# Quadratic attention: the first half's keys folded into 136 virtual keys

## The chip, the cores and the metric

The kernel runs on one core of a Trainium2 chip. The metric is the device time of one execution in microseconds. In the profiles PE is TensorE (PEld its weight loads), DVE is VectorE, ACT is ScalarE, POOL is GpSimd and SP is SyncE, which here does nothing but issue DMAs.

## The reference

A decoder layer on four batches of 1024 tokens of width 256. After a layer norm come 16 heads of width 16 with a causal attention whose weight is the square of the score, without softmax. The reference runs it as a recurrence over chunks; written out it is

```python
A = jnp.einsum('bhcf,bhsf->bhcs', qi, ki) ** 2 * mask          # all keys s <= query c
o = (A @ v) / (A.sum(-1) + 1e-5)[..., None]
x = x + o @ Wo
```

Then an alignment step (per batch, a dynamic-programming "warp" over the distances between 77 context rows and 1024 tokens, with a backward pass that finds the cheapest path, whose result is added to x), and a feed-forward part with two butterfly-structured matrices and a GELU.

## The kernel before

The kernel writes one plan by hand, a list of small units (make_plan), and every engine walks through that list in the same order, doing its share of each unit and waiting on semaphores for the others. Nothing is reordered at run time, so the place of a unit in the plan is its place on each engine's queue.

Attention of a batch runs over steps (group g of four heads, half qc of the queries, tile kt of 128 keys): attention_steps lists 12 per group, 48 per batch. For qc = 0 there are four tiles with 512, 384, 256 and 128 queries (the causal rest), for qc = 1 eight tiles, the first four of them with all 512 queries. Queries and keys stand stacked in 96 rows as bf16 parts (QST, KST), so that one bf16 matmul gives fp32-like scores. A step is: scores on TensorE for two pairs of heads (line 1336), one square per pair on ScalarE into A (line 898), on the diagonal tiles a causal mask on GpSimd (line 805), and the products A x V1 of the four heads on TensorE (line 1353), each head in its own strip of 32 columns, so that the four run beside each other; as fp32 each is recorded as two passes, eight for a step. V1 has the values and a column of ones, whose sum is the denominator. After the last tile of a half, heads_out on VectorE (lines 989 to 999) transposes, divides and stores.

Before a batch's steps: norm, turns (TensorE transposes), qk (projection; ScalarE and VectorE split it into three bf16 parts in QP, lines 889 and 1195 to 1200), parts_out (SyncE stores QP to qk_dram in two pairs, line 628), stack_in (SyncE loads a group's stack from there, 12 DMAs, line 638), value. In the front SyncE does parts_out(0,0), stack_in(0,0), stack_in(0,1), parts_out(0,1), later_inputs (Wo, line 618, and the zero fill of dist, line 621), in that order; the first heads_out waits for the zero fill (s_zero).

Beside the steps the plan weaves other work: in batch 0 the weights' butterflies (chain, up, mix) and batch 1's projection, in batch 1 more of these and batch 2's projection, in batches 2 and 3 the first warp (64 forward and 64 backward rows on VectorE, lines 1032 to 1035 and 1090 to 1093), spread over the steps by balanced(), which gives each step VectorE units in proportion to its TensorE time. The second warp runs beside the feed-forward part. LEAD steps of batch 2 precede the first warp; its first row waits for the distances of batch 1 (unit dist(1,1), stored and loaded again, line 688).

```python
    return [(g, qc, kt) for g in range(NG) for qc in range(L // HALF) for kt in range((qc + 1) * HALF // P)]
```

Of the kernel before, what the change touches and what calls it, by code (L numbers as in the profile page):

```python
# [27 lines left out]
BF16 = mybir.dt.bfloat16  # L28
# [33 lines left out]
A_PAIRS = 5  # L62
FILL = 32 * T * CB // P
# [78 lines left out]
SIZE = dict(qk=17, value=17, wo=17, dist=30, turn_x=8, turn_s=8, turn_f=6, along=9, up=5, w1=5, down=9, chain=5, coef=9, context=2, order=2, w_exp=5,  # L142
# [3 lines left out]
VECTOR = dict(qk=18, wo=7, along=7, stats=8, variance=12, rstd=2, normal=8, forward=8, backward=8, moves=12, meet=65, half=0)  # L146
# [31 lines left out]
def make_plan():  # L178
# [24 lines left out]
    def steps_of(b):  # L203
# [17 lines left out]
    plan += flat([a, c, ("idle", 2)] for a, c in zip(side[4:], links)) + flat([a, c] for a, c in zip(values(0)[:3], links[4:])) + values(0)[3:] + wexp + both(0)  # L221
# [14 lines left out]
    fill = (w[:1] + links[1:2] + w[1:2] + links[2:3] + nx[:2] + links[3:4] + nx[2:4] + links[4:5] + v[2:3] + nx[4:5] + links[5:6] + v[3:]  # L236
            + nx[5:6] + links[6:] + w[2:3] + nx[6:] + p9[:1] + w[3:] + p9[1:] + ns0[:2] + turns(2)
            + two(qk(2)[:2], p8[:2]) + ns0[2:4] + two(qk(2)[2:4], p8[2:]) + ns0[4:5] + two(qk(2)[4:6], p7[:2]) + ns0[5:6] + qk(2)[6:] + ns0[6:]
            + p7[2:] + [("pause",)] * 2 + [("turn_s", 0, 0), ("turn_s", 0, 1), ("dist", 0, 0)] + down)
    steps, hb = steps_of(1), half_back(1, 0)  # L240
    plan += flat(spread(steps[:-8], fill, {**value_due(1), **wo_due(0)}))
    plan += flat(with_values(spread(steps[-8:-1], hb[:5] + [("turn_s", 0, 2), ("turn_s", 0, 3)] + hb[5:6] + [("pause",)] * 2 + [("dist", 0, 1)] + hb[6:]), 2))
    plan += both(2) + steps[-1]

    pairs_of = attention_steps()
    width = lambda n: min(HALF, (pairs_of[n][1] + 1) * HALF - pairs_of[n][2] * P)
# [21 lines left out]
    steps, v, h0, h1 = steps_of(3), values(3), half_back(2, 0), half_back(2, 1)
# [28 lines left out]
def layer(nc, x, ctx_in, Wq, Wk, Wv, Wo, W_exp, b_exp, up_w, up_b, down_w, W_con, b_con, down_b, out):  # L297
# [1269 lines left out]
```

## Time and profile before

| what | value |
|---|---|
| median of 3 timed runs | 804.13 us (803.38 to 805.6) |
| the profiled execution's span | 803.2 us, granted TensorE clock 0.978 on average |
| TensorE busy | 753.5 us, 94% |
| VectorE busy | 489.6 us, 61% |
| ScalarE busy | 423.4 us, 53% |
| GpSimd busy | 153.8 us, 19% |
| attention steps | first scores at 53.1 us, last square at 528 us |

The page's first part gives busy time per engine, its second the same in 40 slices of 20 us, its fourth the chain of work that ended last. A busy share over the whole span mixes stages with different limits, so the stretches have to be read one by one.

### The profile page before, as it was taken

Reading aid. Unit: us, or ns where it says so; the run is one execution under the profiler, and the core shown is the slowest. Engines: PE = TensorE matmul, PEld = TensorE weight load, DVE = VectorE, ACT = ScalarE, POOL = GpSimd, SP = SyncE. Lnnn points to the kernel's source line nnn. Section 1 sums busy time; section 2 is a strip of 40 time slices with the busy share of each in tenths; the row PEclk is TensorE's granted clock in tenths of the full one; section 3 lists DMA queues with packets and bytes.
Section 4 is the critical chain, followed back from the end, with each engine's and each line's share of the span. In section 5 each row is a group of like instructions: output and inputs, shape, how many; then the busy total and the mean of one; then the engine's idle time right before and its main releaser. Section 6 shows DMA issues by size and latency. Waiting matters only on the chain.

```text
span 803.2 us, 12358 instructions
## 1 busy us (share of the span) xinstructions
PE 753.5 (94%) x4083; PEld 388.4 (48%) x4083; DVE 489.6 (61%) x1965; ACT 423.4 (53%) x623; POOL 153.8 (19%) x335
## 2 busy tenths in 40 slices
PE   8896899999999989899999989899999968999998
PEld 7452333354433445232334333454684767568467
DVE  6732965533888314499999899667899884031001
ACT  1245778756877666787777787645303210440320
POOL 3220342241232111221322233020010010200200
PEclk8998999999999999899999999999999979999999
DMA  5483233360342220134530332153431241101001
GB/s 182 142 229 140 81 105 119 105 171 6 127 158 104 63 75 21 36 93 130 171 119 9 97 102 42 26 114 85 78 56 22 38 72 21 13 1 39 14 13 40
DMA packets 57130, 65.48 MB, mean 82 GB/s; under 512 B 21279, under 2 KB 36307, under 8 KB 57067
## 3 DMA queue, kind: packets, MB, share of 16 engines
q1 hardware_dynamic: 49643, 54.20, 22.9%
q0 software_dynamic: 5344, 8.39, 5.7%
q10 hardware_dynamic: 2080, 2.10, 0.8%
q8 instruction: 33, 0.54, 0.3%
q14 instruction: 30, 0.25, 0.1%
HBM read 37.17 MB, written 27.50 MB: 81 GB/s over the span
## 4 chain that ended last, share of the span: by engine, by line
PE 55%; DVE 27%; DMA 7%; ACT 4%; issue 4%; SPq 3%; DVEq 0%; ACTq 0%
PE psO L1353 12%; PE psS L1336 11%; PE psW L1533 8%; PE psS L1523 7%; PE psW L1407 5%; DVE FOLD L1093 4%; DVE FOLD L1035 4%; PE psW L1430 4%; PE psW L1414 3%; ACT ARENA L898 2%; DMA dist<-ARENA 2%; DMA qk_parts<-ARENA 2%; SPq L638 2%; DVE FOLD L1091 2%; DVE FOLD L1033 2%
## 5 line engine op out<-in xcount | busy, mean ns | idle before, releaser
L898 ACT ACTIVATE ARENA<-psS 128x1024 f32<-128x1024 f32 (+3 forms) x384 | 299.4, 811 | 89.7 <-PE psS L1336 87.4
L1336 PE MATMUL psS<-ARENA 96*128 96x512 bf16 (+3 forms) x768 | 186.9, 333 | 16.9 <-ACT ARENA L898 15.8
L805 POOL TENSOR_SCALAR_AFFINE_SELECT ARENA<-ARENA 128x256 f32<-128x256 f32 x256 | 112.1, 442 | 364.4 <-ACT ARENA L898 362.4
L1353 PE MATMUL psO<-ARENA 128*32 128x512 f32 (+3 forms) x1536 | 166.9, 507 | 0.8 <-ACT ARENA L903 0.8
L1336 PEld LDWEIGHTS psS<-ARENA 96*128 96x128 bf16 x768 | 56.4, 98 | 194.3 <-ACT ARENA L898 113.7
L1533 PE MATMUL psW<-W2E,ARENA 128*128 128x256 f32 x512 | 111.8, 379 | 1.8 <-DVE X L1207 1.4
L1533 PEld LDWEIGHTS psW<-W2E,ARENA 128*128 128x128 f32 x512 | 96.7, 189 | 17.5 <-DVE X L1207 1.8
L963 ACT ACTIVATE ARENA<-psS,BEFF 128x512 f32<-128x512 f32 x64 | 43.6, 687 | 89.7 <-PE psS L1523 89.7
L1407 PE MATMUL psW<-XX,ARENA 128*128 128x512 f32 x128 | 66.5, 620 | 2.7 <-DVE ARENA L1195 2.7
L1353 PEld LDWEIGHTS psO<-ARENA 128*32 128x32 f32 x1536 | 30.5, 108 | 63.1 <-issue 44.6
L1523 PE MATMUL psS<-XX,MIXA 128*128 128x512 f32 x128 | 56.2, 593 | 0.7 <-ACT XX L918 0.7
L1309 DVE TENSOR_TENSOR ARENA<-ARENA,psW 128x512 f32<-128x512 f32 x8 | 5.5, 686 | 82.1 <-PE psW L1533 82.1
L1523 PE MATMUL psS<-ARENA,MIXA 128*128 128x512 f32 x128 | 55.3, 592 | 0.0
L1207 DVE TENSOR_TENSOR X<-X,psW 128x512 f32<-128x512 f32 x28 | 19.0, 683 | 49.6 <-PE psW L1499 25.9
L989 DVE STREAM_TRANSPOSE ARENA<-psO 128x512 f32<-128x512 f32 x32 | 22.6, 706 | 38.1 <-PE psO L1353 30.3
L1195 DVE SCALAR_TENSOR_TENSOR ARENA<-psW,ARENA 128x512 f32<-128x512 f32 x32 | 21.9, 683 | 37.9 <-ACT ARENA L889 30.4
L1035 DVE TENSOR_TENSOR_SCAN FOLD<-FOLD,MORE 128x40 f32<-128x40 f32 x128 | 40.3, 315 | 4.5
L1093 DVE TENSOR_TENSOR_SCAN FOLD<-FOLD 128x40 bf16<-128x40 bf16 x128 | 40.1, 314 | 4.5
L1032 DVE TENSOR_TENSOR FOLD<-FOLD 128x40 f32<-128x40 f32 x128 | 27.8, 217 | 20.9 <-DMA MORE<-dist 17.6
L1523 PEld LDWEIGHTS psS<-ARENA,MIXA 128*128 128x128 f32 x128 | 24.3, 190 | 29.8 <-issue 29.7
L1523 PEld LDWEIGHTS psS<-XX,MIXA 128*128 128x128 f32 x128 | 24.0, 190 | 28.8 <-issue 27.5
L1174 DVE TENSOR_SCALAR XX<-X,MV,RS 128x256 f32<-128x256 f32 x96 | 34.5, 423 | 1.9 <-PE psW L1398 1.2
(151 smaller groups left out, 796.9 us busy)
## 6 DMA issues: line engine op xcount, KB each, us to landing
ARENA<-qk_parts SPq DMA_DIRECT2D x192, 128.0 KB, 2.7
qk_parts<-ARENA SPq DMA_DIRECT2D x16, 768.0 KB, 3.6
X<-in_x POOLq DMA_DIRECT2D x3, 1024.0 KB, 7.8
dist<-ARENA SPq DMA_DIRECT2D x1, 2560.0 KB, 8.1
MORE<-dist SPq DMA_DIRECT2D x16, 160.0 KB, 2.2
out<-X ACTq DMA_DIRECT2D x2, 1024.0 KB, 4.9
out<-BIAS POOLq DMA_DIRECT2D x2, 1024.0 KB, 10.0
out<-ARENA POOLq DMA_DIRECT2D x8, 256.0 KB, 4.4
```

The source lines that it names most:

```text
L805: pool.affine_select(out=blk, in_=blk, compare_op=ALU.is_ge, fill=0.0, base=0, pattern=[[0, 2], [1, P]], channel_multiplier=-1).then_inc(s ...
L898: nc.scalar.activation(A[:, (2 * G + a) % A_PAIRS, :, 0:N], psS[:, a, :, 0:N], ACT.Square).then_inc(s_sq, 1)
L963: nc.scalar.activation(HGE[:, h, m], psS[:, (n % 4) // 2, n % 2], ACT.Gelu, bias=BEFF[:, m:m + 1]).then_inc(s_gelu, 1)
L1035: nc.vector.tensor_tensor_scan(row[:, 1:CB + 1], least, DSK[:, t // CH % 2, t % CH], row[:, 0:1], ALU.min, ALU.add).then_inc(s_row, 1)
L1093: nc.vector.tensor_tensor_scan(row[:, 0:CB][:, ::-1], KIND[:, t][:, ::-1], two[:, ::-1], row[:, CB:CB + 1], ALU.subtract, ALU.is_lt).then_ ...
L1174: ins = nc.vector.tensor_scalar(XN[:, t], X[:, b, t], MV[later(what, b)][:, t, 0:1], RS[later(what, b)][:, t:t + 1], ALU.subtract, ALU.mult)
L1336: ins = nc.tensor.matmul(psS[:, a, j, 0:N], KST[0:STACK, g % 2, 2 * a + j, kt * P:(kt + 1) * P], QST[0:STACK, g % 2, 2 * a + j, q0:q0 + N] ...
L1353: ins = nc.tensor.matmul(psO[32 * j:32 * j + 32, o % 2, q0 - qc * HALF:q0 - qc * HALF + N], V1[:, kt, GH * g + j], A[:, (2 * G + j // 2) % ...
L1407: ins = nc.tensor.matmul(W, WQKV[:, k, s * D + m * P:s * D + (m + 1) * P], XNT[:, k, h * HALF:(h + 1) * HALF], start=k == 0, stop=k == KD - 1)
L1430: ins = nc.tensor.matmul(W[:, j * D:(j + 1) * D], ONT[:, g, t * P:(t + 1) * P], WOP[:, g], start=g == 0, stop=g == 1)
L1523: ins = nc.tensor.matmul(psS[:, (n % 4) // 2, n % 2], W1E[:, k, m * P:(m + 1) * P], XFT[b % 2][:, k, h * HALF:(h + 1) * HALF], start=k == ...
L1533: ins = nc.tensor.matmul(sums, HGE[:, h, m, c:c + P], W2E[:, m, 0:D], start=m == 0, stop=m == HT - 1)
```

## The change

For the second half's queries the first 512 keys enter only through sums of products of two key components. Since the weight is (q.k)^2, their contribution to a query is the sum over i, j of q_i q_j S_ij with S_ij = sum over keys of k_i k_j [v, 1]. With S symmetric that is the sum over i of q_i^2 (sum over j of S_ij) minus the sum over i < j of (q_i - q_j)^2 S_ij: 16 + 120 = 136 "virtual keys", vectors with one 1 or with a 1 and a -1, whose scores are squared like any other, and whose values are S. The virtual keys are constant (FRAME, made once on GpSimd); their values are made per batch and group:

- ktok(b, m): TensorE turns the first half's keys from QP into token rows (12 bf16 matmuls), ScalarE copies them into KTOK once the batch's four stores of QP have landed (KTOK lies in QP's memory), VectorE sums each key's components (KSUM).
- phi(b, g, half): VectorE multiplies key components pairwise, one instruction of 128 elements (k_i times the sum) and one of 1024 (k_i times k_i+s) per partition. PHI_ON_POOL is empty: none runs on GpSimd.
- state(b, g): TensorE multiplies V1 with the features over four token tiles, 16 matmuls of 136 columns; ScalarE copies to SUMT. state_t(b, g): two transposes back; ScalarE writes V1's virtual rows.

The second half of a group's queries has five tiles instead of eight: 128 virtual keys; 8 virtual and 120 real; three real tiles, whose last one takes the 8 left-over keys as a tail of its own. That is 9 steps per group, 36 per batch. The shift by 8 makes three widths 392, 264 and 136. The value rows are 17 wide instead of 32. A group's keys are loaded in halves (6 + 6 DMAs), so a stack is 18 DMAs. The plan gives every new unit a place; the old units keep nearly all of theirs.

```diff
...
+VIRTUAL, REST = 4, 8
+FEATURES = HD * (HD + 1) // 2
...
+SPLIT = HALF + REST
+PHI_ON_POOL = ()
...
-    return [(g, qc, kt) for g in range(NG) for qc in range(L // HALF) for kt in range((qc + 1) * HALF // P)]
+    return [(g, qc, kt) for g in range(NG) for qc in range(L // HALF) for kt in (range(VIRTUAL) if qc == 0 else range(VIRTUAL, TAIL))]
+
+
+def queries(kt):
+
+    if kt < VIRTUAL:
+        return kt * P, HALF - kt * P
+    q0 = HALF + max(0, (kt - VIRTUAL - 1) * P - REST)
+    return q0, L - q0
...
+    def states(b):
+
+        return ([[("state", b, 0)]]
+                + flat([[("state_t", b, g)] + phi(b, g + 1), [("state", b, g + 1)]] for g in range(NG - 1)) + [[("state_t", b, NG - 1)]])
...
-    plan += flat([a, c, ("idle", 2)] for a, c in zip(side[4:], links)) + flat([a, c] for a, c in zip(values(0)[:3], links[4:])) + values(0)[3:] + wexp + both(0)
+    plan += flat([a, c, ("idle", 2)] for a, c in zip(side[4:], links)) + flat([a, c] for a, c in zip(values(0)[:3], links[4:])) + values(0)[3:] + wexp[:2] + ktok(0) + wexp[2:] + phi(0, 0) + both(0)
...
+    third = (spread(steps[:LEAD], v[2:3] + hb[:4] + st[0] + hb[4:7] + st[1] + hb[7:9] + v[3:] + st[2] + hb[9:], value_due(2))
+             + spread(steps[LEAD:-5], flat(woven(st[3:], nx[:5] + [("pause",)] * 5 + nx[5:6] + [("pause",)] + nx[6:] + [("pause",)] * 4))
+                      + [("pause",)] * 4 + turns(3) + qk(3) + [("pause",)] * 4 + ktok(3), {u: n - LEAD for u, n in value_due(2).items()})
+             + with_values(steps[-5:-1], 3) + [phi(3, 0) + both(3) + steps[-1]])
...
+        def form_features(eng, b, g, half):
+
+            eng.wait_ge(s_ksum, 2 * b + g // 2 + 1)
+            if b or g:
+                eng.wait_ge(s_ready, ready("state", b, g - 1) if g else ready("state", b - 1, NG - 1))
+            k = KTOK[:, g, HD // 2 * half:HD // 2 * (half + 1), 0:HD]
+            eng.tensor_tensor(out=PHI[half][:, :, 0:HD], in0=k,
+                              in1=KSUM[:, g, HD // 2 * half:HD // 2 * (half + 1)].unsqueeze(2).to_broadcast([P, HD // 2, HD]), op=ALU.mult)
+            eng.tensor_tensor(out=PHI[half][:, :, HD:ROW].rearrange("p n (s d) -> p n s d", s=HD // 2),
+                              in0=k.unsqueeze(2).to_broadcast([P, HD // 2, HD // 2, HD]), in1=pairs_window(g, half), op=ALU.mult
+                              ).then_inc(phi_done(b, g, half)[0], 1)
...
-                    for i, (dst, part) in enumerate(((QST, Q_PART), (KST, K_PART))):
-                        src = qk_dram[b, i, part[slot]].rearrange("(g j d) t -> g d j t", g=NG, j=GH)[g]
-                        sp.dma_start(dst[rows, g % 2], src).then_inc(s_stack[g % 2], 16)
+                    src = qk_dram[b, 0, Q_PART[slot]].rearrange("(g j d) t -> g d j t", g=NG, j=GH)[g]
+                    sp.dma_start(QST[rows, g % 2], src).then_inc(s_stack[g % 2], 16)
+                    src = qk_dram[b, 1, K_PART[slot]].rearrange("(g j d) t -> g d j t", g=NG, j=GH)[g]
+                    sp.dma_start(KST[rows, g % 2, :, 0:HALF], src[:, :, 0:HALF]).then_inc(s_stack[g % 2], 16)
+                for slot in range(len(Q_PART)):
+                    rows = slice(slot, STACK, len(Q_PART))
+                    src = qk_dram[b, 1, K_PART[slot]].rearrange("(g j d) t -> g d j t", g=NG, j=GH)[g]
+                    sp.dma_start(KST[rows, g % 2, :, SPLIT:SPLIT + HALF], src[:, :, HALF:L]).then_inc(s_keys[g % 2], 16)
...
+                elif kind == "ktok":
+                    _, b, m = u
+                    act.wait_ge(s_ready, ready(*u))
+                    act.wait_ge(s_parts_out, 64 * (b + 1))
...
+                    nc.scalar.activation(rows[:, :, 0:HD], got, ACT.Copy)
+                    nc.scalar.activation(rows[:, :, HD:WRAP], got[:, :, 0:WRAP - HD], ACT.Copy).then_inc(s_free[bank(*u)], 1)
...
-                    ins = nc.tensor.matmul(psO[32 * j:32 * j + 32, o % 2, q0 - qc * HALF:q0 - qc * HALF + N],
+                    ins = nc.tensor.matmul(psO[32 * j:32 * j + HD + 1, o % 2, q0 - qc * HALF:q0 - qc * HALF + N],
                                            V1[:, kt, GH * g + j], A[:, (2 * G + j // 2) % A_PAIRS, j % 2, 0:N],
-                                           start=kt == 0, stop=n in last_of)
+                                           start=kt in (0, VIRTUAL), stop=n in last_of and not tail_at(n))
+                if tail_at(n):
+                    for j in range(GH):
+                        ins = nc.tensor.matmul(psO[32 * j:32 * j + HD + 1, o % 2, HALF - REST:HALF], V1[0:REST, TAIL, GH * g + j],
+                                               A[0:REST, (2 * G + j // 2) % A_PAIRS, j % 2, N:N + REST], start=False, stop=True)
...
+                elif kind == "state":
...
+                    for t in range(VIRTUAL):
+                        if t % 2 == 0:
+                            pe.wait_ge(*phi_done(b, g, t // 2))
+                        for j in range(GH):
+                            ins = nc.tensor.matmul(W[32 * j:32 * j + HD + 1, 0:FEATURES], V1[:, t, GH * g + j],
+                                                   PHI[t // 2][:, GH * (t % 2) + j, 0:FEATURES], start=t == 0, stop=t == VIRTUAL - 1)
...
```

## Rows read from the trace of the kernel before

**Rows 1.** The page: busy us (share) of each engine; VectorE's slices; the chain.

```profile
PE 753.5 (94%) x4083; PEld 388.4 (48%) x4083; DVE 489.6 (61%) x1965; ACT 423.4 (53%) x623; POOL 153.8 (19%) x335
...
DVE  6732965533888314499999899667899884031001
...
PE 55%; DVE 27%; DMA 7%; ACT 4%; issue 4%; SPq 3%; DVEq 0%; ACTq 0%
```

**Rows 2.** Stretches: start:end, length, busy PE, PEld, DVE, ACT, POOL, clock, DMA.

```profile
53.10:168.00 114.90, 105.03 (x687) 39.13 (x685) 60.59 (x154) 83.47 (x119) 31.19 (x72) 0.97 0.37 121
168.00:300.00 132.00, 127.40 (x805) 57.15 (x802) 74.38 (x197) 92.04 (x136) 30.67 (x73) 1.00 0.31 92
...
331.80:416.00 84.20, 80.58 (x511) 26.76 (x508) 78.58 (x351) 62.41 (x89) 22.74 (x51) 0.96 0.34 112
416.00:500.10 84.10, 78.70 (x551) 30.30 (x552) 74.88 (x365) 65.72 (x93) 22.95 (x55) 0.98 0.26 71
```

**Rows 3.** Waits, 334 to 500 us, VectorE and TensorE: us, times, longest.

```profile
DVE X L1207 <- PE psW L1430: 2.3, 2, 1.9
...
PE psS L1336 <- ACT ARENA L898: 6.8, 12, 2.0
```

**Rows 4.** Timeline of the front, SyncE and VectorE: start us, us, what, [idle before].

```profile
32.59 16.18 SPq L638 DMA_DIRECT2D ARENA<-qk_parts  x24
48.81 1.11 SPq L628 DMA_DIRECT2D qk_parts<-ARENA  x2
...
70.48 0.72 DVE L989 STREAM_TRANSPOSE ARENA<-psO 128x512 f32<-128x512 f32 x1 [7.57 <-DMA dist<-ARENA]
```

**Rows 5.** The chain that ended last, in the front: start us, us, what.

```profile
49.44 8.54 DMA qk_parts<-ARENA
```

**Rows 6.** Waits of TensorE, 53.5 to 168 us.

```profile
PE psW L1473 <- DVE FOLD L1263: 5.7, 1, 5.7
```

**Rows 7.** The chain, beside the warp: a full step's products and scores.

```profile
379.60 0.99 PE psO L1353 x8
380.59 0.86 PE psS L1336 x4
```

**Rows 8.** Groups by line: what xcount, busy us, mean ns, idle before.

```profile
L898 ACT ACTIVATE ARENA<-psS 128x1024 f32<-128x1024 f32 (+3 forms) x384 | 299.4, 811 | 89.7 <-PE psS L1336 87.4
L1336 PEld LDWEIGHTS psS<-ARENA 96*128 96x128 bf16 x768 | 56.4, 98 | 194.3 <-ACT ARENA L898 113.7 <-issue 71.7
...
L995 DVE TENSOR_TENSOR ARENA<-ARENA,ZT 128x256 f32<-128x256 f32 x32 | 13.8, 431 | 1.1
...
L1050 DVE TENSOR_TENSOR FOLD<-FOLD,LASTROW 128x1107 f32<-128x1107 f32 x2 | 2.6, 1313 | 0.1
```

**Rows 9.** Timeline of TensorE, start of batch 0.

```profile
50.26 0.60 PE L1391 MATMUL psW<-IDENT,ARENA 128*128 128x128 f32 x4
53.10 1.03 PE L1336 MATMUL psS<-ARENA 96*128 96x512 bf16 x4
56.82 1.07 PE L1353 MATMUL psO<-ARENA 128*32 128x512 f32 x8
...
63.39 0.43 PE L1353 MATMUL psO<-ARENA 128*32 128x128 f32 x8
```

**Rows 10.** The page's DMA issues: KB each, median us from issue to landing.

```profile
ARENA<-qk_parts SPq DMA_DIRECT2D x192, 128.0 KB, 2.7
qk_parts<-ARENA SPq DMA_DIRECT2D x16, 768.0 KB, 3.6
```

**Rows 11.** Timeline of VectorE, the first warp's first row and what follows.

```profile
331.44 0.20 DVE L1032 TENSOR_TENSOR FOLD<-FOLD 128x40 f32<-128x40 f32 x1 [12.77 <-DMA MORE<-dist]
...
332.12 1.37 DVE L1154 BATCH_NORM_STATS2 STATS<-X 128x6 f32<-128x256 f32 x4
```

**Rows 12.** Stretches of 20 us: columns as in rows 2.

```profile
320.00:340.00 20.00, 17.07 (x105) 4.31 (x102) 7.80 (x49) 14.25 (x21) 5.27 (x13) 0.88 0.12 25
...
360.00:380.00 20.00, 18.85 (x113) 5.95 (x110) 18.46 (x82) 15.00 (x21) 3.32 (x8) 1.00 0.35 107
```

More of the change, by code:

```diff
@@ L141 @@
 HALVED = ("qk", "value", "wo", "dist")
-SIZE = dict(qk=17, value=17, wo=17, dist=30, turn_x=8, turn_s=8, turn_f=6, along=9, up=5, w1=5, down=9, chain=5, coef=9, context=2, order=2, w_exp=5,
+SIZE = dict(state=13, state_t=4, ktok=7, phi=1, qk=17, value=17, wo=17, dist=30, turn_x=8, turn_s=8, turn_f=6, along=9, up=5, w1=5, down=9, chain=5, coef=9, context=2, order=2, w_exp=5,
             mix=3, bias=4, stats=3, variance=2, root=1, rstd=1, normal=3, pause=4)
-VECTOR = dict(qk=18, wo=7, along=7, stats=8, variance=12, rstd=2, normal=8, forward=8, backward=8, moves=12, meet=65, half=0)
+VECTOR = dict(phi=15, qk=18, wo=7, along=7, stats=8, variance=12, rstd=2, normal=8, forward=8, backward=8, moves=12, meet=65, half=0)
 def in_halves(units):
@@ L231, in make_plan @@
+    fill = (flat(woven(states(0), ahead)) + turns(1)[:2] + pairs(0, 8)[2:3] + turns(1)[2:] + pairs(0, 8)[3:]
+            + two(pairs(0, 9), qk(1)) + [("bias",)] + flat([a, w] for a, w in zip(qk(1)[4:], w1)) + links[:1] + ktok(1))
     steps = steps_of(0)
-    plan += flat(spread(steps[:-3], fill)) + flat(with_values(steps[-3:-1], 1)) + both(1) + steps[-1]
+    plan += flat(spread(steps[:-3], fill, value_due(0))) + flat(with_values(steps[-3:-1], 1)) + phi(1, 0) + both(1) + steps[-1]
     nx, ns0, v, w = norm_x(2), norm_units("student", 0), values(1), wo(0)
@@ L238, in make_plan @@
+    fill = (v[2:3] + flat(woven(states(1), ahead)) + ns0[:2] + turns(2)
             + two(qk(2)[:2], p8[:2]) + ns0[2:4] + two(qk(2)[2:4], p8[2:]) + ns0[4:5] + two(qk(2)[4:6], p7[:2]) + ns0[5:6] + qk(2)[6:] + ns0[6:]
-            + p7[2:] + [("pause",)] * 2 + [("turn_s", 0, 0), ("turn_s", 0, 1), ("dist", 0, 0)] + down)
+            + p7[2:] + ktok(2) + [("pause",)] * 2 + [("turn_s", 0, 0), ("turn_s", 0, 1), ("dist", 0, 0)] + down)
     steps, hb = steps_of(1), half_back(1, 0)
-    plan += flat(spread(steps[:-8], fill, {**value_due(1), **wo_due(0)}))
@@ L454, in layer @@
         BACK = [view_back()] * B
+        KTOK = view(NG * HD * WRAP).rearrange("p (g n c) -> p g n c", g=NG, c=WRAP)
+        LATER_PHI = view(HD // 2 * ROW).rearrange("p (n f) -> p n f", f=ROW)
         at[0] = parts_end
@@ L1203, in _ @@
                         heads_out(*u[1:])
+                elif kind == "ktok":
+                    _, b, m = u
+                    dve.wait_ge(s_free[bank(*u)], made(*u))
+                    nc.vector.tensor_reduce(KSUM[:, 2 * m:2 * m + 2].rearrange("p g n -> p (g n)"),
+                                            KTOK[:, 2 * m:2 * m + 2, :, 0:HD].rearrange("p g n d -> p (g n) d"), axis=AX.X, op=ALU.add).then_inc(s_ksum, 1)
+                elif kind == "phi" and u[1] not in PHI_ON_POOL:
+                    form_features(dve, *u[1:])
                 elif kind in ("wo", "along"):
```

203 lines of the change are left out of this document (153 added, 50 removed).

## The prediction

> **What bounds the kernel now.** I read the page first: TensorE is busy 94% of the span, VectorE 61%, ScalarE 53%, and the forty slices show that these shares do not lie side by side: VectorE is at 8 or 9 tenths in slices 17 to 24 and low around them [rows 1]. So I cut the span where the program changes: the front up to the first scores (53.1 us), batch 0's attention (to 168), batch 1's (to 300), batch 2 until the first warp's first row (331.8), batches 2 and 3 beside that warp (to 500.1), the last attention steps up to the second warp, the feed-forward part. The view by stretches gives each engine's busy time; the three in which most of the removed work lies stand in [rows 2], the last of them in two parts. Batch 1 is TensorE's: 127.4 of 132.0 us busy, with VectorE at 74.4. Batch 0 is TensorE's too, less one hole. The stretch 331.8 to 500.1 is different: TensorE has 159.3 of 168.3 us, and VectorE 153.5. The view of waits from 334 to 500 decides between them [rows 3]: VectorE waited 2.3 us for anything, twice, so what is left of its idle time (168.3 - 153.5 - 2.3 = 12.5 us over 351 + 365 instructions, 17 ns each) are the seams between short instructions that feed each other. VectorE has nothing to give there; TensorE waited 6.8 us for squares. Both are full, because the plan spreads the warp's rows over the attention steps by their cost.
>
> The front ends on a chain of DMAs. SyncE issues 24 stack loads in 16.18 us, 0.67 us each, and only then, at 48.81, the second pair of stores to qk_parts [rows 4], which is down 8.54 us after its issue at 49.44 [rows 5]. Behind it wait the Wo loads and the zero fill of dist, and for that fill VectorE stands 7.57 us at its first heads_out [rows 4], TensorE 5.7 us of it [rows 6].
>
> **What the change removes.** Per group of four heads the second half's queries met eight tiles of keys; now they meet five: one of 128 virtual keys, one of 8 virtual and 120 real ones, and three real ones, with 8 keys as a tail. The widths of a group's steps go from 512, 384, 256, 128, four times 512, 512, 384, 256, 128 to 512, 384, 256, 128, 512, 512, 392, 264, 136 + 8. Three full steps go per group, 12 per batch, 48 in all. On TensorE such a step is 0.86 us of scores and 0.99 us of products [rows 7], so 1.85 us, 22.2 us per batch. ScalarE loses 96 of its 384 squares, the widest ones, so more than a quarter of their 299.4 us [rows 8], but it is nowhere the bound (83.5 of 114.9 us in batch 0, 92.0 of 132.0 in batch 1) [rows 2], so I count that as nothing; it would count if TensorE fell below ScalarE's time. VectorE loses nothing: heads_out still runs 32 times. GpSimd keeps its 256 masks and gets 32 tiny ones; at 153.8 us of 803 it stays cover [rows 1].
>
> **What it adds on TensorE.** A products group takes 1.07 us at 512 columns and 0.43 at 128 [rows 9]: 0.21 per 128 columns and 0.21 once. A state is four such groups of 136 columns: 4 x 0.22 + 0.21 = 1.1 us, 4.4 per batch. Turning it back is two transposes; four take 0.60 us [rows 9], so 0.4, 1.5 per batch. A ktok unit is 12 small bf16 products, each with a 128-column weight load of 98 ns [rows 8]: 1.2 us, 2.4 per batch. The 8-wide tails are 4 scores and 4 products (each product two passes) per group; by 98 ns a weight load at most 1.2 us, at least nothing where the loads hide; I take the middle, 0.6, 2.4 per batch, and 0.2 for the wider steps. Sum 10.9 per batch against 22.2: TensorE gains 11.3 us per batch, in every batch.
>
> **What it adds on VectorE.** Each group's features are two halves of two multiplications, one of 128 and one of 1024 elements. The nearest rows are 1313 ns at 1107 elements and 431 ns at 256 [rows 8], 1.04 ns an element: 1313 - 83 x 1.04 = 1227, and 431 - 128 x 1.04 = 298 ns. A half costs 1.52 us, a group 3.05, all sixteen 49 us. The sums over ktok reduce 512 elements eight times: 431 + 256 x 1.04 = 0.7 us each, 5.6 in all. VectorE goes from 489.6 to about 544 us.
>
> **Stage by stage.**
> Front. A group's stack now takes 18 DMAs, not 12. A half-key load costs between 0.34 us to issue (half the bytes, half the time) and 0.67 (a DMA's issue, whatever it carries). The rows speak for the second: stores of 768 KB issue in 0.56 us each, loads of 128 KB in 0.67 [rows 4, 10]. So the second stores issue 12 x 0.67 = 8 us later, at 56.8 and 57.4 us, and are down 3.6 to 8.5 us after that [rows 5, 10], about 63. This now holds ScalarE: its copies of ktok(0) wait for all four stores, since KTOK lies over QP. Behind them on ScalarE are all squares, and on TensorE w_exp(2), which waits for the bank, and the first scores. Copies, two transposes and their bank: the first scores start at about 65.3, not 53.1 [rows 9]: **+12.2 us** (5 to 15).
> Batch 0: TensorE -11.3; the zero fill, due at the same time after the stores, is no longer waited for: -5.7; the first state waits for phi, +2; in its first half VectorE has more than TensorE (its units up to step 18, each at its mean duration, add up to some 40 us against 37), +2; ScalarE waits at ktok(1) for the stores of qk(1), +1.5. **-11.5 us** (-16 to -6).
> Batch 1: -11.3; the middle, where VectorE is at 8 tenths already [rows 1], is crowded by phi, +3; ktok(2) comes one step behind qk(2,7), while split and store take some 7 us (3.6 for the store alone [rows 10]), +2. **-6.3 us** (-12 to -2).
> Before the warp: the chain is dist(1,1), its store, and the load for which the first row waits until 331.44 [rows 11]. Two states, one turn (2.6 us) and phi(2,1) (3 us, ahead of the student normals on VectorE) now stand before that dist, partly beside each other: **+4 us** (2 to 6). VectorE waits 12.77 us there [rows 11], which hides phi(2,2).
> Beside the warp: 25 of the 48 removed steps lie here (77 steps become 52), and TensorE loses about 33 us net. VectorE gains ten halves of phi, (2,3) and all of (3,0) to (3,3), 15.3, and two sums, 1.4; four statistics instructions (1.4 us [rows 11]) now stand ahead of the warp; the 2.3 us that it waited for TensorE go. **+13 us** (10 to 20: its sum for ktok(3) may also wait up to 8 us for stores that queue behind a stack of 18 loads). TensorE's gain here is worth nothing: it will stand at state for phi, and at the banks of qk and wo.
> Afterwards: 13 steps of nearly the old width and the same other units in another order, 0 (-2 to 2); the feed-forward part is unchanged.
>
> Sum: 12.2 - 11.5 - 6.3 + 4 + 13 = +11.4. The profiled execution spans 803.2 us; the timed runs have a median of 804.13, 0.9 above, so 804.1 + 11.4 = **815.5**.
>
> **The rivals.**
> A, faster. VectorE's 14.8 us of gaps beside the warp are not seams but the shadow of a full TensorE, and long multiplications fill them. Then the 13 us vanish, and TensorE's gains in batches 0 and 1 come without crowding and waits (5 and 3.5 us): 815.5 - 13 - 8.5 = 794. For it: the chain that ended last is TensorE's by 55% [rows 1]. Against it: 2.3 us of waits on VectorE [rows 3]. It decides where the stretch beside the warp grows by less than 4 us. Chance 0.17.
> B, no change. The half loads issue at half the price and the stores land in time: the front loses 6 us instead of 12.2, and the waits at ktok and the crowding (6.5 us) do not come: 815.5 - 6.2 - 6.5 = 803. Chance 0.13.
> C, much slower: TensorE's clock. Beside the warp it would have 159.3 - 25 x 1.85 + 13 = 126 us of work in 181, with holes. In the window 320 to 340, where it was busy 17.07 of 20 us, the granted clock was 0.88, a mean of its two levels (1.2 and 2.4 GHz); in 360 to 380, with 18.85 us, it was 1.00 [rows 12]. It costs nothing until the mean clock there falls under 126 / 181 = 0.70; at 0.60 the stretch is 210 us and the kernel 844. The Trainium skill, page "TensorE: Matmul & The Clock Gate", section "Loop structure matters more than you think", warns that waits between bursts of matmuls let the engine go cold; the row agrees in sign. Chance 0.07.
> D. The change doesn't do what it says: 17-column weights lose the 32-column strips, and the four heads' products no longer run beside each other. A 512-wide group would take up to four times 0.99 us; 16 groups of 3104 columns are 97 full widths, 97 x 3 x 0.99 = 288 us more: some 1100 us. The row's strip of 32 (128*32 [rows 9]) and outputs that still start at 32j speak against it. Chance 0.03.
>
> **Numbers.** Forecast 0.60, A 0.17, B 0.13, C 0.07, D 0.03. The forecast's own bounds, added as if independent, give 805 to 826. The range reaches into A and leaves out half of it with C and D, 796 to 829. A measurement of this kernel can tell about 0.3%, 2.4 us, from no change: faster 0.18, within 0.13, slower 0.69.
>
> **What would show it.** In the changed profile: first scores at 63 to 67 us with ScalarE waiting for qk_parts; VectorE waits of a few us beside the warp while TensorE waits for VectorE there; that stretch 10 us or more longer with VectorE still above 90% busy; batch 1 shorter by 2 to 12 us; phi's long multiplication at 1.2 us. I am wrong if the stretch beside the warp shrinks, or if the first scores still start before 58 us.

## The result and the profile after

The changed kernel takes 829.98 us (median of 4 runs, 827.23 to 831.04) against 804.42: a ratio of 1.0305 with a 95% interval of 1.0275 to 1.0335. It is slower, as forecast, but by 25.6 us and not by 11.4. The page of its profiled execution (span 828.6 us), TensorE, VectorE and VectorE's forty slices, beside [rows 1]:

```profile
PE 722.3 (87%) x4339; PEld 397.3 (48%) x4339; DVE 537.9 (65%) x2038; ACT 352.1 (42%) x603; POOL 180.9 (22%) x382
...
DVE  6725978655996616599998999647899885040000
```

TensorE lost 31 us of busy time and VectorE gained 48, where the sums of the prediction had 45 and 54; TensorE's mean granted clock fell from 0.978 to 0.934, which lengthens its work (the same work in batch 0: 94.1 us busy at 0.93, and 90.5 at 0.98 in the last experiment). Where the time went shows only stage by stage. The table cuts each trace at the first square of a batch, the first row of each warp and the end of the first one:

| stretch | before | forecast change | after | measured change |
|---|---|---|---|---|
| front | 53.7 | +12.2 | 63.8 | +10.1 |
| batch 0 | 114.9 | -11.5 | 101.2 | -13.7 |
| batch 1 | 131.6 | -6.3 | 141.3 | **+9.7** |
| to the first warp | 31.6 | +4 | 35.4 | +3.8 |
| beside the warp | 168.3 | +13 | 177.9 | +9.6 |
| to the second warp | 53.9 | 0 | 59.2 | **+5.3** |
| the rest | 249.2 | 0 | 249.8 | +0.6 |

The stretches of the changed kernel that answer to [rows 2], with the columns named there (the first one is cut at the first scores, as there, so it differs by some tenths from the table):

```profile
63.00:165.00 102.00, 94.93 (x744) 40.52 (x742) 76.19 (x175) 66.07 (x116) 41.60 (x93) 0.93 0.40 131
165.00:306.30 141.30, 119.39 (x882) 59.81 (x880) 89.56 (x220) 73.98 (x130) 40.57 (x81) 0.94 0.29 86
306.30:341.70 35.40, 32.78 (x284) 17.90 (x288) 15.11 (x42) 22.35 (x42) 8.73 (x21) 0.89 0.10 19
341.70:519.60 177.90, 140.03 (x1021) 55.87 (x1013) 164.53 (x732) 91.04 (x158) 45.03 (x105) 0.87 0.30 87
519.60:578.80 59.20, 53.65 (x300) 29.88 (x300) 37.16 (x118) 28.55 (x46) 9.29 (x22) 0.94 0.30 56
```

One stretch from one trace has a spread of its own. In the runs below that leave a stretch as it is here, batch 0 has 101.2 to 102.8 us, batch 1 138.9 to 141.3, the stretch beside the warp 176.7 to 177.9.

In batch 1 TensorE has 119 of 141 us of work, where before it had 127 of 132: it now stands 22 us, and no engine is full. Something is waited for. Beside the warp VectorE has 164.5 of 177.9. The view of waits there, answering to [rows 3] (us, times, longest):

```profile
DVE X L1352 <- PE psW L1613: 1.0, 1, 1.0
...
PE psW L1566 <- DVE ARENA L1333: 9.6, 4, 6.1
PE psW L1592 <- DVE ARENA L654: 9.3, 3, 4.6
PE psW L1582 <- DVE ARENA L1338: 5.3, 1, 5.3
PE psW L1557 <- DVE X L1352: 4.8, 1, 4.8
```

VectorE waits 1 us in 178, and TensorE for VectorE at qk (L1566), state (L1592), ktok and the turns: the roles have changed, as forecast.

The front, SyncE's timeline and ScalarE's, answering to [rows 4, 5]:

```profile
30.15 0.70 SPq L708 DMA_DIRECT2D ARENA<-qk_parts  x1
...
41.76 0.60 SPq L708 DMA_DIRECT2D ARENA<-qk_parts  x1
42.40 0.59 SPq L710 DMA_DIRECT2D ARENA<-qk_parts  x1
...
49.41 4.65 SPq L714 DMA_DIRECT2D ARENA<-qk_parts  x6
54.11 1.11 SPq L699 DMA_DIRECT2D qk_parts<-ARENA  x2
...
59.99 0.60 ACT L998 ACTIVATE ARENA<-psW 128x512 f32<-128x512 f32 x1 [11.16 <-DMA qk_parts<-ARENA]
```

The second stores go out at 54.1 us behind 36 loads, which began at 30.15, and ScalarE stands 11.2 us for them at ktok(0). And the end of batch 1, SyncE's and ScalarE's timeline in the changed kernel:

```profile
285.51 0.57 SPq L708 DMA_DIRECT2D ARENA<-qk_parts  x1
...
293.73 3.78 SPq L714 DMA_DIRECT2D ARENA<-qk_parts  x6
297.62 2.78 SPq L725 DMA_DIRECT2D dist<-ARENA  x2
...
303.74 0.69 ACT L1073 ACTIVATE ARENA<-psW,AA 103x512 f32<-103x512 f32 x1 [11.80 <-DMA dist<-ARENA]
304.46 1.28 ACT L1078 ACTIVATE ARENA<-ARENA 39x512 f32<-39x512 f32 x2
305.76 0.66 ACT L1040 ACTIVATE ARENA<-psW 128x256 f32<-128x256 f32 x2
306.31 3.67 ACT L1033 ACTIVATE ARENA<-psS 128x1024 f32<-128x1024 f32 x4
```

and SyncE in the kernel before:

```profile
290.04 2.60 SPq L649 DMA_DIRECT2D dist<-ARENA  x2
292.68 8.30 SPq L638 DMA_DIRECT2D ARENA<-qk_parts  x12
```

Before, the two stores of dist(0,1) went out ahead of the loads of stack_in(2,1). Now 18 loads stand ahead of them for 12.1 us, ScalarE's dist(1,0) waits 11.8 us for the store, and behind it on ScalarE stand batch 2's values and first squares. This is the theory for batch 1's loss; the rival was that VectorE's crowding and the granted clock (0.94, 1.00 before) cost it and the wait only fills lost time.

### The profile page after: what moved, and what is told of

Read it like the earlier page. It is cut to its first block, busy times and chain, and to the rows that moved or that the text cites. A ratio compares the mean times of both kernels' runs of the same rounds, so it can differ in the third digit from the quotient of the medians.

```text
span 828.6 us, 13086 instructions
## 1 busy us (share of the span) xinstructions
PE 722.3 (87%) x4339; PEld 397.3 (48%) x4339; DVE 537.9 (65%) x2038; ACT 352.1 (42%) x603; POOL 180.9 (22%) x382
## 4 chain that ended last, share of the span: by engine, by line
PE 43%; DVE 37%; DMA 7%; issue 5%; SPq 4%; ACT 3%; POOL 1%; DVEq 0%; POOLq 0%; ACTq 0%
PE psW L1716 8%; PE psS L1706 7%; PE psS L1486 7%; PE psO L1508 6%; DVE FOLD L1173 4%; DVE FOLD L1231 4%; PE psW L1613 3%; PE psW L1572 2%; DMA qk_parts<-ARENA 2%; DVE ARENA L654 2%; DVE FOLD L1171 2%; DMA dist<-ARENA 2%; DVE FOLD L1229 2%; DVE STATS L1292 2%; PE psW L1566 2%
## 5 line engine op out<-in xcount | busy, mean ns | idle before, releaser
L1033 ACT ACTIVATE ARENA<-psS 128x1024 f32<-128x1024 f32 (+6 forms) x288 | 209.0, 747 | 100.8 <-PE psS L1486 78.7
L907 POOL TENSOR_SCALAR_AFFINE_SELECT ARENA<-ARENA 128x256 f32<-128x256 f32 x256 | 122.9, 483 | 365.1 <-ACT ARENA L1033 363.9
L1486 PE MATMUL psS<-ARENA 96*128 96x512 bf16 (+6 forms) x576 | 146.2, 332 | 20.6 <-ACT ARENA L1033 19.9
L1508 PE MATMUL psO<-ARENA 128*17 128x512 f32 (+6 forms) x1152 | 120.5, 493 | 0.5 <-POOL ARENA L907 0.5
L1486 PEld LDWEIGHTS psS<-ARENA 96*128 96x128 bf16 x576 | 44.6, 101 | 148.1 <-ACT ARENA L1033 88.2
L1566 PE MATMUL psW<-XX,ARENA 128*128 128x512 f32 x128 | 65.1, 621 | 14.4 <-DVE ARENA L1333 14.3
L1508 PEld LDWEIGHTS psO<-ARENA 128*17 128x17 f32 x1152 | 19.5, 97 | 43.8 <-issue 37.4
L654 DVE TENSOR_TENSOR ARENA<-ARENA 128x1024 f32<-128x1024 f32 x32 | 40.2, 1255 | 0.0
L1557 PE MATMUL psW<-IDENT,XX 128*128 128x128 f32 x192 | 28.4, 289 | 11.9 <-DVE X L1352 4.8
L1170 DVE TENSOR_TENSOR FOLD<-FOLD 128x40 f32<-128x40 f32 x128 | 27.6, 215 | 17.1 <-DMA MORE<-dist 13.7
L1566 PEld LDWEIGHTS psW<-XX,ARENA 128*128 128x128 f32 x128 | 22.0, 191 | 33.9 <-DVE ARENA L1333 20.8
```

The costliest lines, as they stand in the source:

```text
L654: eng.tensor_tensor(out=PHI[half][:, :, HD:ROW].rearrange("p n (s d) -> p n s d", s=HD // 2), in0=k.unsqueeze(2).to_broadcast([P, HD // 2, ...
L907: last = pool.affine_select(out=blk, in_=blk, compare_op=ALU.is_ge, fill=0.0, base=REST if steps[n][2] == VIRTUAL + 1 else 0, pattern=[[0, ...
L1033: nc.scalar.activation(A[:, (2 * G + a) % A_PAIRS, :, 0:N], psS[:, a, :, 0:N], ACT.Square).then_inc(s_sq, 1)
L1486: ins = nc.tensor.matmul(psS[:, a, j, 0:N], keys, QST[0:STACK, g % 2, 2 * a + j, q0:q0 + N], start=True, stop=True)
L1508: ins = nc.tensor.matmul(psO[32 * j:32 * j + HD + 1, o % 2, q0 - qc * HALF:q0 - qc * HALF + N], V1[:, kt, GH * g + j], A[:, (2 * G + j // ...
L1557: ins = nc.tensor.transpose(W[:, t * P:(t + 1) * P], XN[:, 4 * h + t, k * P:(k + 1) * P], IDENT[:])
```

## Experiments

Each starts from the changed kernel unless another is named. A stretch is given as in the table. Ratios are to the kernel before on the same chip, whose median was 802.6 to 805.8 us.

**Dist's store ahead of the stack again.**

```diff
-            late = [max(place["qk", b, 7], place["scores", b - 1, NS - 1, 1]) if b else 0 for b in range(B)]
+            late = [max(place["qk", b, 7], place["scores", b - 1, NS - 1, 1], place["dist", 0, 1] + 1 if b == 2 else 0) if b else 0 for b in range(B)]
```

> One thing is changed in the changed kernel: on SyncE's queue the 18 loads of stack_in(2,1) are issued behind the two stores of dist(0,1), as they were in the kernel before, and no longer ahead of them. Theory (queue): in the changed kernel these loads take SyncE from 285.5 to 297.5 us, the store of dist(0,1) is issued at 297.6, and ScalarE's dist(1,0) stands 11.8 us for it with batch 2's squares behind it. Then batch 1 goes from 141.3 to about 131, nothing is paid for it later, and the kernel takes 818 to 822 us instead of 830. Rival (crowding): batch 1 is long since VectorE and the granted clock (0.85 in its last 21 us) limit it, and the wait only uses up time that was lost anyway: not more than 2 us are gained, 828 to 830.

Measured: 821.8 us (ratio 1.0186, 1.016 to 1.0211), batch 1 132.4 us instead of 141.3. ScalarE's dist(1,0) now:

```profile
300.42 0.69 ACT L1073 ACTIVATE ARENA<-psW,AA 103x512 f32<-103x512 f32 x1 [2.87 <-DMA dist<-ARENA]
```

The wait fell from 11.8 to 2.9 us, batch 1 by the same 8.9 (6.5 to 8.9, by the spread of batch 1 in runs that leave it alone), and nothing was paid later (34.4, 176.8 and 57.0 us in the next stretches). The theory holds.

**The same order put into the kernel before.**

```diff
+            behind = {("dist", 0, 1): place["scores", 1, NS - 1, 1] + 1}
...
+                if at_unit in behind.values():
+                    dist_out(0, 1)
...
-                elif kind == "dist":
+                elif kind == "dist" and u not in behind:
```

> The kernel before, with nothing changed but SyncE's order at the end of batch 1: the two stores of dist(0,1) are issued behind the loads of stack_in(2,1) and not ahead of them, as the changed kernel has it. Theory (queue): the 12 loads begin at 292.7 us and take SyncE 8 us, so the stores go out at about 300.8 and not 290.0 and are down 5.6 us later, at 306.4; ScalarE's dist(1,0), now at 297.7, waits for them with batch 2's squares behind it: batch 1 grows from 131.6 to 139 to 141 and the kernel takes 811 to 815 us. Rival (only the changed kernel, short of TensorE work there, feels the wait): 804 to 807 us.

Measured: 811.0 us, 1.0096 (1.006 to 1.0133) of the kernel before; batch 1 137.9 instead of 131.6 (the theory had 139 to 141), and 1.9 more before the warp.

```profile
303.15 0.69 ACT L940 ACTIVATE ARENA<-psW,AA 103x512 f32<-103x512 f32 x1 [8.44 <-DMA dist<-ARENA]
```

So the order alone costs some 8 us (4.8 to 10.7 by the interval), in a kernel that has no virtual keys: it is a price of the place on SyncE's queue, not of the new arithmetic. Part of it comes after the wait: in the stretch before the warp the granted clock was 0.89 (1.00 before) and TensorE was busy 30.3 us (28.0 before).

**The second group's stack behind the second stores.**

```diff
                         stack_in(0, 0)
-                        stack_in(0, 1)
                     if u[1:] == (0, 7):
                         later_inputs()
+                        stack_in(0, 1)
```

> In the changed kernel the 18 loads of stack_in(0,1) are moved on SyncE's queue from behind those of stack_in(0,0) to behind the second pair of stores to qk_parts and the later inputs. Theory (queue): ScalarE waits 11.2 us at ktok(0) for these stores, which are issued at 54.1 us only because 36 loads of 0.64 us each stand ahead of them; with 18 ahead they go out some 11 us earlier, the first scores start at 53 to 56 us instead of 63.8, and the kernel takes 819 to 822 us, if the loads for group 1, now down at about 70 us, are still in time for its scores (at some 88). Rival (front is bound otherwise): the stack's own landing or VectorE's splits of qk(0) hold the first scores; they start after 60 us, and the kernel takes 826 to 830.

Measured: 816.35 us (1.012, 1.0088 to 1.0151). The first square at 53.6 us, 10.2 earlier, batch 0 unchanged at 101.2. SyncE's second stores and ScalarE's ktok(0) now:

```profile
41.97 1.12 SPq L699 DMA_DIRECT2D qk_parts<-ARENA  x2
...
50.80 0.60 ACT L998 ACTIVATE ARENA<-psW 128x512 f32<-128x512 f32 x1 [1.74 <-PE psW L1582]
```

The stores go out 12.1 us earlier, and ktok(0) waits for TensorE and no longer for them. The theory holds; the other stretches were shorter by 3.4 us in sum as well, none of them by more than 1.3, which this edit doesn't explain.

**KTOK over the parts that are stored first.** KTOK and BACK change places in QP's memory, so that the copies need only the first two stores.

```diff
-                    act.wait_ge(s_parts_out, 64 * (b + 1))
+                    act.wait_ge(s_parts_out, 64 * b + 32)
...
+            if g == 0 and half:
+                eng.wait_ge(s_parts_out, 64 * (b + 1))
```

> In the changed kernel KTOK lies over the parts of both K and Q that are stored second, and ScalarE's copies into it wait for all four stores of a batch. Here KTOK lies over the parts that are stored first, and waits for the first two stores alone; only the second half of the features of a batch's first group still waits for all four, on VectorE. Theory: the waits at ktok are on the path in each batch: 11.2 us at ktok(0) go, and the first scores start when the first stack has landed, at 53 to 58 us; 3.7 us at ktok(2) and 8.2 at ktok(3) go from ScalarE. The kernel takes 812 to 820 us. Rival: only the front is on the path, and there the heads_out of VectorE, which waits for the zero fill of dist behind the late second stores, takes part of the gain back, as it did in the kernel before (7.6 us there): 822 to 826 us.

Measured: 817.5 us (1.0148, 1.0116 to 1.0181), within the theory's numbers, but by its mechanism only in part. The front ended 6.7 us earlier and batch 0 gave 7.3 back: VectorE now stood 4.9 us for the same stores at the second half of the features, and the first state and the products behind it.

```profile
DVE ARENA L654 <- DMA qk_parts<-ARENA: 4.9, 1, 4.9
```

These two numbers hold a difference of the clock as well: this execution's granted clock was 0.57 from 12 to 24 us, the changed kernel's 1.00 (told in the last section). Beside the runs of the unchanged front at 0.57 (67.2 and 67.8 us, batch 0 102.0 and 102.8) the front ended 10 to 11 us earlier and batch 0 gave 6 back, so 4 to 5 us of the front's gain are left; the median, too, fell by 12.5 us where the profiled executions differ by 9. The rest of the gain came in batch 1, 134.3 instead of 141.3 (138.9 to 141.3 in the runs that leave it alone). The changed kernel at ktok(2), ScalarE, then 10 and 6 us of all engines (columns as in [rows 2]), then ScalarE in this run:

```profile
257.16 0.60 ACT L998 ACTIVATE ARENA<-psW 128x512 f32<-128x512 f32 x1 [3.70 <-DMA qk_parts<-ARENA]
...
249.00:259.00 10.00, 6.82 (x77) 3.37 (x75) 9.64 (x27) 5.20 (x10) 2.47 (x6) 1.00 0.46 171
259.00:265.00 6.00, 5.44 (x25) 3.23 (x26) 3.33 (x8) 3.38 (x6) 1.72 (x6) 0.51 0.48 149
```

```profile
252.88 0.59 ACT L1000 ACTIVATE ARENA<-psW 128x512 f32<-128x512 f32 x1
```

TensorE was busy 6.8 of 10 us around the wait, and right after it the granted clock was 0.51, near the lower of its two levels (1.2 and 2.4 GHz), for 6 us with 5.4 busy. Of the 5 to 7 us 3.7 are the wait; that the rest is the clock after it is argued from these rows and was not tested by itself.

**The three edits together.** No new lines.

> The three edits that gained time are put together: stack_in(2,1) behind dist(0,1), stack_in(0,1) behind the second stores and the later inputs, KTOK over the parts that are stored first. Theory (each removes a wait of its own): front 53.6 us as with the second edit alone, batch 0 101, batch 1 141.3 less the 9 of the first and the 4 to 7 of the third, so 125 to 129; then 34.5, 176.7, 59.5 and 249: the kernel takes 800 to 806 us, the time of the kernel before. Rival (the first and the third edit remove the same lost time in batch 1, of which VectorE and the granted clock are the floor): batch 1 stays at 131 to 134 and the kernel takes 806 to 812 us.

Measured: 801.4 us, 0.9972 (0.994 to 1.0003) of the kernel before: no difference that these runs can tell. Batch 1:

```profile
158.80:284.60 125.80, 116.33 (x882) 58.45 (x880) 87.96 (x216) 73.86 (x130) 38.80 (x81) 0.99 0.31 90
```

125.8 us is 15.5 less than in the changed kernel; dist's store ahead of the stack gave 8.9 and KTOK's place 7.0. They add, within the spread, and the clock is back at 0.99. The rival, a common floor, falls. The front ended at 57.3 us and not at 53.6; its granted clock from 12 to 24 us was 0.60, and 1.00 with the second edit alone.

**Features on GpSimd for batches 2 and 3.**

```diff
-PHI_ON_POOL = ()
+PHI_ON_POOL = (2, 3)
```

> The features of batches 2 and 3 (16 halves of two multiplications each) are made by GpSimd and not by VectorE; all else is the changed kernel. Theory (VectorE is the bound beside the warp): VectorE loses ten halves of 1.57 us there, 15.7 us, and the stretch beside the warp goes from 177.9 to 162 to 168, the kernel to 814 to 820. Rival (cover gone): GpSimd's long multiplication takes about twice VectorE's 1.26 us (a row of 2048 elements on GpSimd took 4.5 us, so 2.25 us for 1024), a half some 2.8 us, and the masks of the next steps stand behind it on GpSimd, or VectorE's own instructions grow longer beside it: the stretch stays within 3 us of 177.9 or grows, and the kernel takes 827 us or more.

Measured: 835.2 us (1.0372, 1.0337 to 1.0407), slower still; the stretch beside the warp 181.2 us. The rival's numbers, and its second reason. One moment of it, GpSimd and VectorE:

```profile
457.87 2.08 POOL L654 TENSOR_TENSOR ARENA<-ARENA 128x1024 f32<-128x1024 f32 x1
...
457.88 2.10 DVE L1228 TENSOR_TENSOR FOLD<-FOLD 128x40 bf16<-128x40 bf16 x1
```

An instruction of 40 elements took 2.10 us and ended with GpSimd's, 459.98 and 459.95. The group it belongs to, in the changed kernel and in this run:

```profile
L1228 DVE TENSOR_TENSOR FOLD<-FOLD 128x40 bf16<-128x40 bf16 x63 | 12.2, 193 | 1.8
```

```profile
L1228 DVE TENSOR_TENSOR FOLD<-FOLD 128x40 bf16<-128x40 bf16 x63 | 17.7, 281 | 1.8
...
L654 POOL TENSOR_TENSOR ARENA<-ARENA 128x1024 f32<-128x1024 f32 x10 | 20.7, 2074 | 0.0
```

The mean of 281 ns hides five that overlap the features (1.3 us on average) among many of 0.18. VectorE was rid of 15.4 us of features and its busy time still rose, from 164.5 to 168.3: the other instructions took 19 us more. A busy engine can be a blocked one. The Trainium skill, page "SBUF — State Buffer", section "Who interferes with whom", states that a VectorE instruction with two inputs in SBUF contends with a GpSimd instruction that reads SBUF, that the port pair they share is an exclusive lock, and that the order of issue decides who stands. The row at 457.88 agrees: it began 0.01 us behind GpSimd's and ended with it.

**One eighth of the long multiplication.** The features keep old values from the second group on, so this part of the computation is left out.

```diff
-                              in0=k.unsqueeze(2).to_broadcast([P, HD // 2, HD // 2, HD]), in1=pairs_window(g, half), op=ALU.mult
+                              in0=k.unsqueeze(2).to_broadcast([P, HD // 2, some, HD]), in1=near, op=ALU.mult
```

(some is 1 but for the first group of batch 0.)

> The changed kernel with one eighth of the long multiplication of the features (128 of 1024 elements) in every group but the first of batch 0; the rest of the features keeps old values, so part of the computation is left out. VectorE loses about 0.95 us in each of 30 halves, 28 in all, ten halves of them (9.5 us) beside the warp. Theory (VectorE is the bound beside the warp and off the path elsewhere): the stretch beside the warp goes from 177.9 to 167 to 170, batches 0 and 1 lose 0 to 3 us each, the kernel takes 815 to 820 us. Rival (the stretch is held by TensorE's waits at state and qk, or by the granted clock): it loses less than 4 us and the kernel takes 824 us or more.

Measured: 809.5 us (1.0065, 1.0033 to 1.0098). Beside the warp:

```profile
331.30:498.60 167.30, 133.94 (x1029) 56.39 (x1022) 155.10 (x732) 91.39 (x158) 43.08 (x107) 0.91 0.32 93
```

9.4 us of VectorE's work less, 9.4 to 10.6 us of time less: there VectorE is the bound, one for one. The expectation (815 to 820 us for the kernel) was too small in the rest: batch 0 lost 3.2 to 4.8 us and batch 1 3.9 to 6.3, so the features cost time there too. In batch 1 VectorE is full for a while as well: 9.64 of 10 us in the row at 249 us above.

**The last steps in another order.**

```diff
-nf[6:7] + nf[9:11], tf[2:] + nf[7:9], tf[:2] + wo(3)[:2],
-                  hb[:4], hb[4:7], hb[7:9]]
+nf[6:7] + nf[9:11], tf[2:] + nf[7:9], wo(3)[:2] + hb[:2] + tf[:2],
+                  hb[2:5], hb[5:7], hb[7:9]]
```

> The changed kernel; in the last steps of batch 3 wo(3,0), wo(3,1) stand ahead of the transposes of the feed-forward part, not behind, and the norm of student 3's first half is spread over the last four steps, not the last three. Theory 1 (the planner's order there costs the time): the stretch from the first warp's end to the second goes from 59.2 to 55 to 57, the kernel to 826 to 828 us. Theory 2 (five steps of the last half group are too few to cover a chain of fixed length, wo, norm, transposes, dist): the stretch stays at 58 to 60, and the kernel at 829 to 831; only more steps behind the first half of the last group, as in the run with virtual keys in two batches (53.0), bring it back.

Measured: 826.5 us, the stretch to the second warp 57.2. But kernels above whose last steps are unchanged have 57.0, 57.0, 57.1, 59.2, 59.6, 59.7 and 59.8 there, and the ratio of 1.029 (1.0247 to 1.0334) overlaps that of the changed kernel: this tells nothing of the order.

**Virtual keys in batches 0 and 1 alone,** with the three edits; batches 2 and 3 with steps and plan of the kernel before. The core of it (the rest passes the batch to every function of a step):

```diff
+WITH = (0, 1)
...
+    if b not in WITH:
+        return [(g, qc, kt) for g in range(NG) for qc in range(L // HALF) for kt in range((qc + 1) * HALF // P)]
```

> Virtual keys in batches 0 and 1 alone, with the three edits of e5_all; batches 2 and 3 keep the 48 steps, the order and the plan of the kernel before (their K is still loaded in two halves). Theory (TensorE bounds the first two batches, VectorE the stretch beside the warp, so the exchange pays in the first two alone, and the last steps of batch 3 again cover the norms of student 3): front 53.6, batch 0 101, batch 1 125 to 132, then 32, 168, 54 and 249 as in the kernel before: 783 to 791 us, 14 to 22 us faster than before. Rival (the gain of the first two batches is owed to work that is pushed into the next stretch, or 18 loads a stack delay batches 2 and 3): 795 us or more.

Measured: 792.2 us (787.25 to 794.53), 0.9861 (0.9819 to 0.9904) of the kernel before: faster than both kernels. The profile is of the execution that took 787.25 us. Batch 1, beside the warp and to the second warp:

```profile
155.70:284.50 128.80, 115.72 (x858) 56.71 (x856) 84.10 (x210) 72.31 (x124) 36.29 (x81) 0.99 0.29 87
...
315.50:483.00 167.50, 157.40 (x1069) 55.31 (x1066) 153.04 (x714) 128.97 (x184) 47.05 (x109) 0.99 0.32 93
483.00:536.00 53.00, 48.48 (x257) 26.54 (x256) 36.39 (x118) 28.52 (x43) 5.06 (x9) 1.00 0.34 63
```

The stretch beside the warp is as in [rows 2] again (168.3 there), the one to the second warp 53.0 (53.9 before), and batches 0 and 1 keep their gain. The theory's stretches came in each but the front (57.2; its clock is told in the last section) and batch 0 (98.5, shorter than the 101); its upper end, 791, is 1 us below the median. TensorE's busy time is 90.5 us in batch 0 (105.0 before) and 115.7 in batch 1 (127.4 before), at clocks of 0.98 and 0.99: 14.5 and 11.7 us less, where the forecast had 11.3 each (batch 1 has no ktok(2) here).

Not tested is how much of this gain the kernel before would have by SyncE's order in the front alone, without virtual keys: in that kernel VectorE stands 7.57 us for the zero fill behind the stack's loads [rows 4], and TensorE 5.7 of it [rows 6].

## Why the prediction was right and where it failed

**Front, +12.2:** right. A half-key load takes 0.63 us of SyncE from one issue to the next: the full price, not half, as the bound from [rows 4, 10] said. The stores went out at 54.1 us (forecast 56.8) and the front measured only +10.1 because the first load began at 30.15 us and not at 32.59 [rows 4]: the granted clock from 12 to 24 us was 1.00, and 0.72 in the profile before. Between executions with the same clock there the change costs 12.8 us (66.5 against 53.7, at 0.72) and 12.3 to 12.9 (67.2 and 67.8 against 54.9 in the kernel before with dist late, at 0.57).

**Batch 0, -11.5:** right, -13.7. TensorE's busy time fell by 10.9 us (forecast 11.3), and VectorE no longer waits for the zero fill. TensorE's idle time fell by 2.8 us, where the terms for waits and crowding add up to -0.2. The features cost 3.2 to 4.8 us there (the run with short features), the crowding was priced at 2.

**Batch 1, -6.3: the step that failed,** by 16 us. Two waits of it were wrong. First, the prediction walks through SyncE's queue in the front and not at the end of batch 1, where the plan's shorter last part moves dist(0,1) behind the last scores, and with it, on SyncE, behind stack_in(2,1). That was priced at nothing because it wasn't seen: some 8.9 us, shown from both sides, by undoing it in the changed kernel and by doing it in the kernel before. Second, ktok(2) was seen and priced at 2 us for the store; it cost 4.6 to 7.0. With both waits gone batch 1 takes 125.8 us, where the terms that are left give 131.6 - 11.3 + 3 = 123.3. TensorE's gain came as forecast (116.3 us busy against 127.4); its idle time grew by 4.9 us where the crowding had 3, and the 2.9 us that dist(1,0) still waits in that run may be part of it.

**Before the warp, +4:** right, +3.8.

**Beside the warp, +13 (10 to 20):** the mechanism is right, the size was 9.6, just under the range. VectorE's busy time rose by 11.1 us, its idle time fell from 14.8 to 13.4. The features and the two sums took 16.7 us there, as forecast, and the statistics 1.6 less; the rest of VectorE's work took some 4 us less than before, which no term had, and these runs don't show why. The loss that was allowed for at ktok(3), whose wait came (8.2 us on ScalarE), cost VectorE nothing, and TensorE had 38 us to spare. Rival A's reading, that VectorE's gaps are TensorE's shadow, falls: the gaps stayed.

**Afterwards, 0 (-2 to 2):** wrong, +5.3, and +3.1 to +5.9 in the other runs with these steps; the cause stays open. I counted steps of the same width and the same units, and not how many stand behind the last group's first half: five now, eight before. The wo, norm, transposes and dist of student 3 follow one another, and less of that chain fits beside the steps. With the old steps it is 53.0. Whether the number of steps or the units' order does it is not separated, since the two came back together. A third reading, not tested either, is the clock. This stretch up to the last square, after and before:

```profile
519.60:551.80 32.20, 28.95 (x189) 14.44 (x188) 19.00 (x58) 17.46 (x28) 6.96 (x18) 0.89 0.20 50
```

```profile
500.10:528.40 28.30, 25.62 (x166) 12.44 (x162) 19.30 (x60) 18.28 (x28) 4.41 (x10) 1.00 0.26 61
```

Here 3.3 of the 3.9 us are TensorE's longer busy time, at a granted clock of 0.89 and not 1.00. Over the whole stretch the clock was 0.97 in the runs with 57.0 and 57.1 us and 0.91 to 0.94 in those with 59.2 to 59.8, but 0.94 in the one with 57.2.

**Rivals:** B needed the half price for a half load, and rows of the front refute it. C's condition was a mean clock below 0.70 beside the warp; it was 0.87 with TensorE idle 38 of 178 us (0.97 with 9 of 168 before), and with these 38 us to spare it cost nothing there. The trace agrees in sign with the section of the Trainium skill that the prediction names, "Loop structure matters more than you think" on the page "TensorE: Matmul & The Clock Gate". D fell: full products take 1.05 us, beside 1.07 [rows 9].

```profile
67.57 1.05 PE L1508 MATMUL psO<-ARENA 128*17 128x512 f32 x8
```

A and B take off 8.5 and 6.5 us for waits and crowding, where the stages' terms for them add up to 10.5 and 8.5; nothing hangs on the 2 us. Nor is VectorE low behind slice 24, as the first paragraph has it: it is at 6 to 9 tenths there [rows 1], which touches no term.

The sum 12.2 - 11.5 - 6.3 + 4 + 13 became 10.1 - 13.7 + 9.7 + 3.8 + 9.6 + 5.3 + 0.6 = 25.4, the difference of the two spans. The two terms that failed worst are off by 16.0 and 5.3; the others came out 7.3 lower together than forecast, 3.4 of it beside the warp, and hid a third of that.

## What to carry to other kernels

A change that takes work from one engine and gives it to another pays only in the stretches that the first one bounds; the same code was worth 19 us in batches 0 and 1 once its waits were gone (16.4 and 2.8; 13.4 and 5.8 in the run with the three edits) and cost 10 us beside the warp, so it is worth making it a choice of the stage. When a plan is re-cut, walk every in-order queue at each seam, the one that only issues DMAs first: ask which store now stands behind which loads, and who waits for it. And read what a wait covers: waiting for all four stores where two were needed cost a further 5 to 7 us in one batch.

## What the runs showed of the hardware

The length of a load hardly matters to the issuing queue: 64 KB and 128 KB loads over 16 partitions both took 0.59 or 0.60 us to issue (the rows of the front at 41.76 and 42.40), with 0.04 between them.

```profile
ARENA<-qk_parts SPq DMA_DIRECT2D x12, 128.0 KB, 2.5
ARENA<-qk_parts SPq DMA_DIRECT2D x24, 64.0 KB, 2.5
```

GpSimd's multiplication of 1024 elements took 2.07 us, VectorE's 1.24; and VectorE's instructions with two inputs in SBUF that began while it ran stood until it ended. So did a tensor_scalar of 128x16 (1.32 us instead of 0.17); shuffles beside it and a reduction that had begun before it kept their length.

The front takes different times in different executions, with the granted clock from 12 to 24 us. Three of them, the profile after, the run with features on GpSimd and the run with dist's store ahead:

```profile
12.00:24.00 12.00, 11.04 (x43) 5.83 (x43) 8.95 (x36) 3.46 (x8) 1.47 (x6) 1.00 0.17 54
```

```profile
12.00:24.00 12.00, 11.46 (x38) 7.13 (x39) 6.20 (x30) 2.42 (x6) 1.47 (x6) 0.72 0.12 34
```

```profile
12.00:24.00 12.00, 11.82 (x36) 7.81 (x37) 6.03 (x30) 2.08 (x6) 1.47 (x6) 0.57 0.11 35
```

TensorE was busy 11.0 to 11.8 of 12 us, at a clock of 1.00, 0.72 and 0.57, and the first square stands at 63.8, 66.5 and 67.8 us. In the 12 us ahead of these the clock was 1.00 in all three, with TensorE busy 9.5, 9.8 and 8.7 us. The kernel before had 0.72 in its profile (53.7 us). The fronts of 57.1 to 57.3 us among the experiments had 0.57 to 0.60, the one of 53.6 had 1.00. What decides between them these runs don't show; it is some 4 us of any single execution, more than the 0.3% on which the chances rest.
